# Layer 1's first pair of tiles in an order of its own: the second tile's dots start while the vectors' rows are spread, and both tiles' scores come before the first turn

**Profile.** How to read it: one execution, slowest core, us unless ns; L and a number is a source line. 1 busy time by engine, 2 the same in 40 slices (tenths; PEclk the granted TensorE clock), 3 DMA queues, 4 the chain that set the end, 5 groups by cost and what they waited for, 6 DMA issues and landing times. The chain is left out here.

```text
span 3250.3 us, 64177 instructions
## 1 busy us (share of the span) xinstructions
PE 3146.7 (97%) x19289; PEld 2706.5 (83%) x19289; DVE 2345.7 (72%) x4897; ACT 1689.5 (52%) x4177; POOL 2040.7 (63%) x2669
## 2 busy tenths in 40 slices
PE   8999978999999999999999999998799999999998
PEld 6777757988888888898899888887588888888886
DVE  6777655677777777777777777774688878788786
ACT  2111115555555555555555555553466666666665
POOL 4555546566666566666666666641477877877775
PEclk9999988999999999999999999998899999999999
DMA  4333320111111111111111111111422222222220
GB/s 140 122 118 125 104 71 22 42 49 48 45 52 45 52 45 52 45 52 45 52 45 52 42 50 42 53 37 61 153 92 92 86 97 89 89 97 86 91 97 26
DMA packets 122858, 227.53 MB, mean 70 GB/s; under 512 B 14256, under 2 KB 14256, under 8 KB 122800
## 3 DMA queue, kind: packets, MB, share of 16 engines
q1 hardware_dynamic: 120240, 218.45, 19.9%
q0 software_dynamic: 2560, 8.39, 0.9%
HBM read 142.90 MB, written 83.89 MB: 70 GB/s over the span
## 5 line engine op out<-in xcount | busy, mean ns | idle before, releaser
L855 POOL TENSOR_TENSOR w_first<-xd,v_row 128x512 f32<-128x512 f32 x504 | 715.4, 1432 | 362.7 <-DMA xd<-x_scratch 325.7
L1234 PE MATMUL hp<-yT_hi,big_hi 128*128 128x256 f32 x2048 | 595.1, 291 | 0.3 <-DVE yT_lo L1096 0.3
L1234 PE MATMUL hp<-yT_lo,big_hi 128*128 128x256 f32 x2048 | 580.1, 283 | 0.0
L1234 PE MATMUL hp<-yT_hi,big_lo 128*128 128x256 f32 x2048 | 580.1, 283 | 0.0
L1248 PE MATMUL wop<-big_hi,hT_hi 128*128 128x512 f32 x1024 | 424.3, 414 | 0.0
L922 ACT ACTIVATE w_first<-w_first 128x512 f32<-128x512 f32 x504 | 316.9, 629 | 165.6 <-POOL w_first L855 165.5
L1248 PE MATMUL wop<-big_hi,hT_lo 128*128 128x512 f32 x1024 | 402.3, 393 | 0.0
L1248 PE MATMUL wop<-big_lo,hT_hi 128*128 128x512 f32 x1024 | 400.3, 391 | 0.0
L1234 PEld LDWEIGHTS hp<-yT_hi,big_hi 128*128 128x128 f32 x2048 | 393.1, 192 | 7.7 <-DVE yT_lo L1096 1.0
L1234 PEld LDWEIGHTS hp<-yT_lo,big_hi 128*128 128x128 f32 x2048 | 393.3, 192 | 2.8
L1234 PEld LDWEIGHTS hp<-yT_hi,big_lo 128*128 128x128 f32 x2048 | 393.3, 192 | 0.0
(11 more groups left out here) (196 smaller groups left out, 7899.2 us busy)
## 6 DMA issues: line engine op xcount, KB each, us to landing
xt<-in_x SPq DMA_DIRECT2D x64, 256.0 KB, 2.7
x_scratch<-x SPq DMA_DIRECT2D x64, 256.0 KB, 2.0
xa<-x_scratch SPq DMA_DIRECT2D x64, 256.0 KB, 2.7
att_hi_scratch<-att_hi SPq DMA_DIRECT2D x64, 256.0 KB, 2.0
att_lo_scratch<-who SPq DMA_DIRECT2D x64, 256.0 KB, 2.0
att_scratch<-attT SPq DMA_DIRECT2D x64, 256.0 KB, 2.0
att_hi<-att_hi_scratch SPq DMA_DIRECT2D x64, 256.0 KB, 2.8
att_lo<-att_lo_scratch SPq DMA_DIRECT2D x64, 256.0 KB, 3.7
```

The source lines that it names most:

```text
L855: nc.gpsimd.tensor_tensor(terms[:, k % TR, :], xd[:], v_row[:, k, :], ALU.mult).then_inc(terms_ready, 1)
L1234: ins = nc.tensor.matmul(hp[half][:, s * 2 * P:(s + 1) * 2 * P], a, b, start=c == 0 and i == 0, stop=c == KC - 1 and i == 2)
```

**Old kernel.**

| | before |
|---|---|
| median of three runs | 3252.72 us |
| the profiled execution, its time | 3252.24 us |
| the profiled execution, its span | 3250.3 us |
| TensorE matmul busy | 3146.7 us (97%) |
| VectorE busy | 2345.7 us (72%) |
| GpSimd busy | 2040.7 us (63%) |
| ScalarE busy | 1689.5 us (52%) |
| mean granted clock of TensorE | 0.986 |

**Task.**

```python
Wh = jnp.einsum('bnf,hfo->bhno', x, W)
f1 = jnp.einsum('bhno,ho->bhn', Wh, a[:, :O])
f2 = jnp.einsum('bhno,ho->bhn', Wh, a[:, O:])
e = f1[:, :, :, None] + f2[:, :, None, :]
e = jnp.where(e > 0, e, LEAKY_ALPHA * e)
e = jnp.where(adj[None, None] > 0, e, NEG_INF)
attn = jax.nn.softmax(e, axis=-1)
return jnp.einsum('bhnm,bhmo->bhno', attn, Wh)
```

**Patch.** The steps -2 and -1 are replaced by `first_pair()` on GpSimd, ScalarE and TensorE; the other engines run them as before. GpSimd now makes the first four products of tile 1 ahead of tile 0's `diag`, and the other four and tile 1's `diag` ahead of tile 0's `prob`. ScalarE sums all eight products of tile 1 ahead of tile 0's exponential, copies the first turn and takes two dots of tile 2 ahead of the second exponential. TensorE forms both tiles' scores, then the first turn, the aggregation of tile 0, and only then the second turn.

```diff
-            def run(eng, step):
-
-                for p in range(-2, 2):
+            def run(eng, step, first=-2):
+
+                for p in range(first, 2):
                     step(p)
...
+                def first_pair():
+
+                    products_of(1, 0, 1, range(0, 4))
+                    at.pool_diag(nc, pool, 0, 0, 0, i64)
+                    products_of(1, 0, 1, range(4, NV))
+                    at.pool_diag(nc, pool, 1, 0, 1, i64)
+                    at.pool_prob(nc, pool, 0)
+                    products_of(2, 1, 0, range(0, 2))
+                    at.pool_prob(nc, pool, 1)
+                    products_of(2, 1, 0, range(2, 6))
+                    at.pool_diag(nc, pool, 2, 1, 0, i64)
+                    products_of(2, 1, 0, range(6, NV))
+                    products_of(3, 1, 1, range(0, 2))
...
-                run(pool, step)
+                first_pair()
+                run(pool, step, first=0)
...
+                def first_pair():
+
+                    dots(1, 0, 1, range(NV))
+                    at.act_exp(nc, act, 0)
+                    at.act_turned(nc, act, 0, 0, 0, agg_done)
+                    dots(2, 1, 0, range(0, 2))
+                    at.act_exp(nc, act, 1)
+                    y_hi(0, 0, 0, 0)
+                    y_hi(0, 0, 0, 1)
+                    at.act_turned(nc, act, 1, 0, 1, agg_done)
+                    dots(2, 1, 0, range(2, 4))
+                    y_hi(0, 0, 1, 0)
+                    y_hi(0, 0, 1, 1)
+                    dots(2, 1, 0, range(4, NV))
...
-                run(act, step)
+                first_pair()
+                run(act, step, first=0)
...
+                def first_pair():
+
+                    at.pe_scores(nc, pe, 0, same_graph)
+                    at.pe_scores(nc, pe, 1, same_graph)
+                    at.pe_turn(nc, pe, 0, ident)
+                    aggregate(0, 0, 0)
+                    at.pe_turn(nc, pe, 1, ident)
+                    aggregate(0, 0, 1)
+                    at.pe_scores(nc, pe, 2, same_graph)
...
-                run(pe, step)
+                first_pair()
+                run(pe, step, first=0)
```

**Effect.** About level: a run takes 0.21% less time than it did.

The kernel after takes 3244.51 us, the median of 17 runs (3240.78 to 3247.53), against 3251.73 us for the kernel before (17 runs, 3247.37 to 3255.0). The ratio is 0.9979, with a 95% interval of 0.9972 to 0.9986. Applied to 3251.73 us, that is 6.8 us less, with 4.6 to 9.1 inside the interval.

A forecast was written before the change was run, and what follows sets the result against it. TensorE was taken to bound the kernel from the first projection on; that start 7.7 us earlier, less 1.0 us of waiting for a bank, gave 6.7 us less: 3246.0 us, range 3241.5 to 3250.0.

The forecast's parts named there:

- the chances: For the whole kernel's time: 0.53 for faster by over 0.2%, 0.43 for within 0.2%, 0.04 for slower by over 0.2%.
- TensorE bounds the kernel from the first projection on: From the first projection, at 508.92 us before, TensorE is busy all the time at full clock.
- the second turn comes 4.7 us earlier: Ahead of the projection: tile 1's last dot near 484.5, 7 us earlier, and the second turn near 493.8, 4.7 us earlier.
- the exponential of tile 0 comes near 485 us on the old scale: On ScalarE: near 485 rather than 482.38 us, as VectorE's dots, softmax steps and the spreading run beside products.
- the order of the aggregation is worth some 3 us: On TensorE: tile 0's aggregation no longer stands behind the second turn, worth some 3 us more.
- the start of the products beside the spreading brings something: Two products fit beside the spreading of the rows; the other six take 1.3 to 1.7 us each from about 473.
- TensorE loses about 1 us for a bank behind the first projection: ScalarE takes later tiles' dots ahead of the projection's first exponential, so TensorE may stand about 1 us for a bank.
- The third turn: Opposite case: late preparation of tiles 2 and 3 stalls TensorE here and in next projections, some 11 us, ending at 3256.

**Why the prediction was right, and where its steps missed.**

The main cause of the faster kernel is the shorter stretch before TensorE's first projection: from the start of the vectors' spreading to that projection it takes 38.63 us, 8.79 less than the 47.42 of the kernel before. Two reorderings make it: ScalarE sums tile 1's dots without first standing at tile 0's exponential (4.87 us, ahead of the transpose of tile 1's probabilities, called the second turn), and tile 0's aggregation on TensorE and tile 1's `yT_hi` on ScalarE no longer stand behind work that waits for something else (3.92 us, behind the second turn). The predicted 3246.0 us and the range of 3241.5 to 3250.0 held the measured 3244.51, and the chances were nearly even between faster and no change, where the ratio of 0.9979 (0.9972 to 0.9986) leaves the question of 0.2% open as well. That the forecast of 6.7 us and the measured 6.8 agree to 0.1 is partly luck: the steps below were off by more than that, and the interval goes from 4.6 to 9.1.

Point by point:

- That TensorE bounds the kernel from the first projection on, so that a shift of its start reaches the end: it held as far as one execution can show it. From the first projection to the first output copy it took 61.28 us before and 61.52 after.
- That the dots of the second tile no longer wait for the first tile's exponential, and the second turn comes 4.7 us earlier: it came 4.87 us earlier, 32.12 us after the start of the stretch instead of 36.99. With tile 0's aggregation put back behind the second turn, but the new order of the dots kept, the stretch took 42.59 us, 4.83 less than before. With the dots, products and scores in their old order, but all that follows as in the changed kernel, it took 43.95 us, 5.32 more than with the new order, and the second turn came at 37.44. The scores' part in this, both tiles' scores ahead of the first turn, no run isolated. In the changed kernel tile 1's softmax steps ended at 487.40, 4.12 us after its scores began at 483.28; behind the first turn the scores would have begun at 487.06, and the second exponential, at 489.18, would have come some 2 us later. That is an estimate from these rows.
- That the exponential of tile 0 comes near 485 us on the old scale: it came 23.86 us after the start of the stretch, which is 485.4 on that scale. The reason given covers less than half of the delay. The prediction named the softmax steps and the spreading, slowed by the products beside them. In the trace VectorE had the steps ready at 481.53 (481.11 and 0.42), 22.08 us after the start of the stretch where it was 20.84 before, so 1.24 later. The exponential was 2.98 later: it started at 483.31, right behind the eighth dot, which stands ahead of it in ScalarE's list; VectorE then shows 2.21 us idle for it. The contention is real on single operations: a VectorE dot took 1.52 us beside a product and 0.69 without one, and three operations of the spreading took 3.60 us, where one alone took 0.69. But VectorE was not what the exponential waited for in the end. What counts is that the products which feed the queue were slowed as well, to 1.56 us each (6.24 for four) against 1.26 with VectorE at rest in the kernel before. The Trainium skill, SBUF — State Buffer, section "SBUF: two separate sides", says that a VectorE operation with two inputs in SBUF and a GpSimd operation that reads SBUF exclude each other for a whole instruction, and that the one that starts first goes first. The trace agrees: the dot pays 0.83 us more, while the first softmax step, which reads its scores from PSUM, kept its 0.42 us beside a product. The last softmax step, with both inputs in SBUF, kept 0.42 as well, but it started at 481.11, just ahead of the product at 481.16, and that product took 1.49 us.
- That the order of the aggregation is worth some 3 us: this term was too small by 0.9 us and left out a part of the mechanism. Behind the second turn 3.92 us were gained. The prediction put this down to TensorE alone, where tile 0's aggregation no longer stands behind the second turn. The runs showed that ScalarE's list has to move with it. With only the aggregation and tile 0's `yT_hi` moved in the kernel before, it took 8.80 us from the second turn to the projection, with tile 1's `yT_hi` taken ahead of the later dots of tile 2 as well 6.51 us, against 10.43 without either. In the changed kernel, which also has 6.51, putting the aggregation back behind the turn made it 9.63, and putting three dots back ahead of `yT_hi` made it 9.16. Of the 3.92 us that both bring, the aggregation alone brings 1.63, and ScalarE's later list with the old order of the aggregation 0.80. The predicted 3 us are what the aggregation's place is worth once ScalarE's list is right (9.63 - 6.51 = 3.12), and not what it is worth by itself.
- That the start of the products beside the spreading brings something: little. With tile 0's `diag` put back ahead of them, the second turn came at 33.60 us, against 32.12 to 32.96 in three kernels with the early start, and the time of the whole kernel stayed the same (a ratio of 0.9978, with the early start 0.9979). With these early products alone in the kernel before, the stretch took 48.03 us, 0.6 more than without them. Kernels with the same lists differ by up to 0.8 us there.
- That TensorE loses about 1 us for a bank behind the first projection: it waited 0.7 us, for the reason named. ScalarE takes tile 3's first dot ahead of the projection's exponential, and that dot waited 3.21 us for a product. The product itself waited for the load of tile 3's rows, which landed 2.59 us after GpSimd's last product of tile 2: there is one buffer `xd`, and the load waits until all eight products of the tile before have been made. So the bank is late by a transfer as well as by ScalarE's order, which the prediction did not name. The rows of the changed kernel:

```profile
503.50 5.43 POOL L855 TENSOR_TENSOR w_first<-xd,v_row 128x512 f32<-128x512 f32 x4 [2.59 <-DMA xd<-x_scratch]
```

```profile
504.88 0.63 ACT L937 ACTIVATE w_first<-w_first 128x512 f32<-128x512 f32 x1 [3.21 <-POOL w_first L855]
...
505.51 0.58 ACT L952 ACTIVATE ex<-hp 128x512 f32<-128x512 f32 x1
```

The sum was put at 7.7 - 1.0 = 6.7 us. By the trace it is 8.79 - 0.7 = 8.1 us, and by the times 6.8 us with 4.6 to 9.1 in the interval. So the start was forecast 1.1 us too small (7.7 for 8.79) and the wait 0.3 too large. The two measured numbers don't contradict each other; whether 1.3 us are lost further on, or are the spread of the executions, stays open; in the two profiles nothing was lost from the first output copy to the last, 1684.3 us before and 1683.3 after. The third turn, which the prediction feared as a stall of 11 us, shows no wait of TensorE at all.

**What to carry to other kernels.**

In a start-up where every engine runs its own list in order, ask of each entry on the critical path what stands ahead of it in that list and waits for something else. Moving a producer forward pays in full only when its reader moves too: with the aggregation alone the start came 0.81 us earlier, with ScalarE's reader moved along 3.47 us. An early start of side work is worth little where the chain behind it waits for something else, and it can slow a neighbour: three of VectorE's operations took 3.60 us beside two early products, where one alone took 0.69. And a wait that is there in one profile and absent in the next can be the clock's doing, as the next section shows.

**What the runs showed of the hardware.**

TensorE came into the first projection at half clock, and how long it stayed there differed from execution to execution. The granted clock is the value behind the busy times of the five engines. The kernel before, whose projection starts at 508.92:

```profile
509.00:510.00 1.00, 1.00 (x5) 1.00 (x6) 0.43 (x1) 1.00 (x3) 1.00 (x1) 0.50 0.00 0
...
513.00:514.00 1.00, 1.00 (x8) 1.00 (x8) 0.26 (x1) 0.00 (x0) 0.00 (x0) 0.75 0.00 0
514.00:515.00 1.00, 1.00 (x11) 1.00 (x10) 0.27 (x1) 0.90 (x3) 0.00 (x0) 1.00 0.00 0
```

And after, whose projection starts at 498.08:

```profile
500.00:501.00 1.00, 1.00 (x7) 1.00 (x6) 0.00 (x0) 0.48 (x3) 0.92 (x1) 0.50 0.05 16
501.00:502.00 1.00, 1.00 (x9) 1.00 (x9) 0.24 (x1) 0.67 (x2) 0.00 (x0) 0.83 0.15 18
```

At 0.50 (1.2 GHz) a projection's matmul of 256 columns shows as 0.41 us in the timeline, at 1.00 (2.4 GHz) as 0.28, and from one such matmul to the next it takes 0.21 and 0.12 us. So each microsecond at half clock costs some 0.44 us, an estimate from these two. The rise came 4.4 us behind the projection's start before and 3.1 us behind it after. The two differ without the change's doing, as it seems: with only two early products added to the kernel before, whose projection then started at 508.97, the rise came 2.5 us behind it, at 511.48:

```profile
511.27 0.41 PE L1236 MATMUL hp<-yT_lo,big_hi 128*128 128x256 f32 x1
511.48 0.35 PE L1236 MATMUL hp<-yT_hi,big_lo 128*128 128x256 f32 x1
511.67 0.27 PE L1236 MATMUL hp<-yT_hi,big_hi 128*128 128x256 f32 x1
```

Over the eight profiled kernels it lies between 2.5 and 5.7 us, and the time from the first projection to the first output copy between 60.4 and 62.7. Less TensorE's wait behind the projection and 0.44 us for each microsecond at half clock, it is 59.3 to 59.6 us in all eight. So the changed kernel did lose its 0.7 us of wait, and some 0.57 us of it (1.3 us less at half clock) came back by the clock in this one execution; that is why the 61.28 and 61.52 us of the two kernels differ by only 0.24.
